# Extra products placed ahead of the value products, and the start's transfers and clearing moved between engines

## The edit

- In a slot TensorE does the weight totals and the v, att, back, up and down products ahead of the value products instead of behind them.
- VectorE reads each of them in the same slot (one slot earlier than before), and GpSimd's normalising and quantising events also move one slot earlier.
- ScalarE sends the first shift rows itself, on a semaphore of its own; SyncE sent them before, behind the weight loads.
- Of the first entry's rows, ScalarE sends the highest part of q; SyncE sends the highest part of k ahead of the mask and constant rows.
- The value tile v_aug is cleared by VectorE ahead of its slots, where GpSimd did it before.
- The weights are loaded in slots 3 to 10 instead of -7 to 0, the rest of x and ctx in slots 1 and 2 instead of slot 1, and the weights are summed, rounded, clipped and turned up to 9 slots later. The statistics of the next pair move two slots later.

```diff
@@ -151,18 +151,19 @@
 
         PE_ENTRY = {"shift0": -3, "shift1": 1, "att": 10, "back": 12, "y_turn": 17, "up0": 19, "up1": 21,
                     "h_turn": 27, "down": 30}
-        DVE_ENTRY = {"nm0": 3 - AHEAD, "nm1": 7 - AHEAD, "att": 11, "back": 13, "y_max": 15, "silu0": 20, "silu1": 22,
-                     "h_max0": 23, "h_max1": 24, "down": 31}
-        POOL_ENTRY = {"y": 13, "y_quant": 15, "h_quant": 24}
+        DVE_ENTRY = {"nm0": 3 - AHEAD, "nm1": 7 - AHEAD, "att": 10, "back": 12, "y_max": 14, "silu0": 19, "silu1": 21,
+                     "h_max0": 22, "h_max1": 23, "down": 30}
+        POOL_ENTRY = {"y": 12, "y_quant": 14, "h_quant": 23}
         PE_PAIR = {"k": -10, "q": -9}
-        DVE_PAIR = {"stats": -14}
+        DVE_PAIR = {"stats": -12}
         ACT_PAIR = {"k": -10, "q": -9, "hi_k": -9, "hi_q": -8, "mid_k": -8, "mid_q": -7}
-        POOL_PAIR = {"xn": -14, "mask_k": -10, "mask_q": -9, "rest_k": -9, "rest_q": -8, "low_k": -8, "low_q": -7}
+        POOL_PAIR = {"xn": -12, "mask_k": -10, "mask_q": -9, "rest_k": -9, "rest_q": -8, "low_k": -8, "low_q": -7}
         ROWS_AT = -8
-        V_PE, V_DVE = -7, -6
-        W_AT = {"w_sum1": 1, "w_sum2": 3, "w_total": 5, "w_round1": 7, "w_round2": 8, "w_clip1": 8, "w_clip2": 9,
-                "w_turn1": 12, "w_turn2": 14}
-        W_DVE = {"w_total": 6}
+        V_AT = -7
+        X_REST_AT, WEIGHTS_AT = 1, 3
+        W_AT = {"w_sum1": 8, "w_sum2": 12, "w_total": 13, "w_round1": 14, "w_round2": 15, "w_clip1": 15, "w_clip2": 16,
+                "w_turn1": 17, "w_turn2": 20}
+        W_DVE = {"w_total": 13}
         LAST = U * (B - 1) + 32
 
         def of_entry(table, s):
@@ -174,20 +175,20 @@
         def of_weights(s, table=W_AT):
             return [(w, 0) for w, at in table.items() if s == at]
 
-        def of_v(at, first, s):
-            return [("v", p) for p in range(PAIRS) if s == (2 * U * p + at if p else first)]
+        def of_v(s):
+            return [("v", p) for p in range(PAIRS) if s == (2 * U * p + V_AT if p else -1)]
 
         def pe_events(s):
-            return of_weights(s) + of_pair(PE_PAIR, s) + of_v(V_PE, -1, s) + of_entry(PE_ENTRY, s)
+            return of_weights(s) + of_pair(PE_PAIR, s) + of_v(s) + of_entry(PE_ENTRY, s)
 
         def dve_events(s):
-            return of_entry(DVE_ENTRY, s) + of_weights(s, W_DVE) + of_v(V_DVE, 0, s) + of_pair(DVE_PAIR, s)
+            return of_entry(DVE_ENTRY, s) + of_weights(s, W_DVE) + of_v(s) + of_pair(DVE_PAIR, s)
 
         def act_events(s):
             return of_weights(s) + of_entry(PE_ENTRY, s) + of_pair(ACT_PAIR, s)
 
         def pool_events(s):
-            return of_weights(s) + of_entry(POOL_ENTRY, s) + of_v(V_DVE, 0, s) + of_pair(POOL_PAIR, s)
+            return of_weights(s) + of_entry(POOL_ENTRY, s) + of_v(s) + of_pair(POOL_PAIR, s)
 
 
         MIX = ("h_turn",)
@@ -261,12 +262,11 @@
 
 
             first = slice(0, T)
+            sp.wait_ge(S["first_hi"], 1)
+            part_to_rows(sp, 1, 0, 0, first, S["entry0_rows"])
             sp.wait_ge(S["aug_set0"], 2)
             sp.wait_ge(S["dve_consts"], 2)
             aug_to_rows(0, first, S["entry0_rows"])
-            for o in (1, 0):
-                sp.wait_ge(S["first_hi"], 2 - o)
-                part_to_rows(sp, o, 0, 0, first, S["entry0_rows"])
             sp.wait_ge(S["first_mid"], 1)
             part_to_rows(sp, 1, 0, 1, first, S["entry0_rows"])
             sp.wait_ge(S["first_low"], 1)
@@ -306,7 +306,7 @@
 
             for s in range(-AHEAD, LAST):
                 for what, b in of_entry(PE_ENTRY, s):
-                    if what in ("shift0", "shift1"):
+                    if what in ("shift0", "shift1") and (what, b) != ("shift0", 0):
                         send_shift(b, int(what[-1]))
                 for p in range(1, PAIRS):
                     at = s - (2 * U * p - AHEAD + ROWS_AT)
@@ -318,10 +318,11 @@
                         aug_to_rows(p, slice(0, 2 * T), aug_rows[p])
                     if 0 <= at < 2 * PARTS:
                         pair_part(p, at)
-                if s + AHEAD < 2 * PIECES:
-                    load_weights(s + AHEAD)
-                if s + AHEAD == 2 * PIECES:
+                if 0 <= s - WEIGHTS_AT < 2 * PIECES:
+                    load_weights(s - WEIGHTS_AT)
+                if s == X_REST_AT:
                     sp.dma_start(x_sb[:, 4:B, :], x[4:B].rearrange("b c t -> c b t")).then_inc(S["ld_x_rest"], 16)
+                if s == X_REST_AT + 1:
                     sp.dma_start(c_sb[:, 4:B, :], ctx_in[4:B].rearrange("b c t -> c b t")).then_inc(ld_c[4], 16)
                 for what, b in of_entry(DVE_ENTRY, s):
                     if what == "down":
@@ -419,11 +420,6 @@
             v = sel[:, U * HD:O_COLS].rearrange("p (i j) -> p i j", i=2)
             nc.gpsimd.affine_select(out=v, in_=v, compare_op=ALU.not_equal, fill=1.0, base=-HD,
                                     pattern=[[-16, 2], [-32, 4]], channel_multiplier=1).then_inc(S["consts"], 1)
-            for i in range(2):
-                link(nc.gpsimd.memset(v_aug[:, i], 0.0))
-                ins = nc.gpsimd.memset(v_aug[:, i, 16:16 + V_LEN].rearrange("s (n d) -> s n d", d=VH)[:, :, HD:HD + 1], 1.0)
-                ins.then_inc(S["v_clear"], 1)
-
             def pair_normalise(p):
                 pool.wait_ge(S["ln_stats"], p + 2)
                 if p == 1:
@@ -526,7 +522,7 @@
             first_part(1, 1)
             first_part(0, 1)
 
-            for k, done in ((1, "first_mid"), (2, "first_low")):
+            for k, done in enumerate(("first_hi", "first_mid", "first_low")):
                 act.wait_ge(S[done], 2)
                 for g, by in enumerate(SEGMENTS):
                     if by[0] == k:
@@ -595,10 +591,15 @@
                     nc.scalar.activation(dst, src, ACT.Copy, bias=-ROUND).then_inc(S["w_copied"], 1)
 
             def copy_shift(b, half):
-                if b >= 1:
-                    act.wait_ge(S["shift_in"], 16 * (2 * b - 1 + half))
+                if b == 1 and half == 0:
+                    act.wait_ge(S["shift0_in"], 16)
+                elif b >= 1:
+                    act.wait_ge(S["shift_in"], 16 * (2 * b - 2 + half))
                 nc.scalar.activation(negm[:, half, :], ps_pv[0:NM, SHIFT_COL:SHIFT_COL + T // 2].bitcast(BF16),
                                      ACT.Copy).then_inc(S["shift_out"], 1)
+                if b == 0 and half == 0:
+                    act.wait_ge(S["shift_out"], 1)
+                    act.dma_start(rows[SHIFT_ROW::2 * STEP, 0, 0:UQ, 0, 0:T], negm[:, 0, :]).then_inc(S["shift0_in"], 16)
 
             for s in range(-AHEAD, LAST):
                 if 0 <= s < SLOTS:
@@ -738,6 +739,11 @@
             turn_projection(2)
             dve.wait_ge(S["mask_turned"], 1)
             nc.vector.tensor_copy(mask_t[:].rearrange("s b c -> s (b c)"), turn_bank["mask"][:, 0:B * DC]).then_inc(S["positions"], 1)
+            for i in range(2):
+                link(nc.vector.memset(v_aug[:, i], 0.0))
+                ins = nc.vector.memset(v_aug[:, i, 16:16 + V_LEN].rearrange("s (n d) -> s n d", d=VH)[:, :, HD:HD + 1], 1.0)
+                ins.then_inc(S["v_clear"], 1)
+
             def pair_stats(p):
                 dve.wait_ge(S["ld_x2"] if p == 1 else S["ld_x_rest"], 16)
                 dve.wait_ge(S["xn_ready"], p + 1)
@@ -1065,7 +1071,10 @@
             for s in range(-AHEAD, LAST):
                 if 0 <= s < SLOTS:
                     if s % UQ == 0:
-                        pe.wait_ge(S["shift_in"], 16 * (s // UQ + 1))
+                        if s == 0:
+                            pe.wait_ge(S["shift0_in"], 16)
+                        else:
+                            pe.wait_ge(S["shift_in"], 16 * (s // UQ))
                     to_exp = take_exp(("exp", s))
                     for c in range(DC):
                         exp_scores(to_exp, s, 0, c)
@@ -1076,31 +1085,33 @@
                     for c in range(DC):
                         max_scores(to_max[0], s + AHEAD, 0, c)
                         max_scores(to_max[1], s + AHEAD, 1, c)
+
+                for what, i in pe_events(s):
+                    if what == "w_total":
+                        weight_totals()
+                    if what == "v":
+                        project(what, i, take_vec(("v", i))).then_inc(S["vec_full"], 1)
+                    if what == "att":
+                        gather_heads(i)
+                    if what == "back":
+                        turn_back(i)
+                    if what in ("up0", "up1"):
+                        up(i, int(what[-1]))
+                    if what == "down":
+                        down(i)
                 if 2 <= s < SLOTS + 2:
                     attend(s // 2 - 1, s % 2)
                 for what, i in pe_events(s):
-                    if what == "w_total":
-                        weight_totals()
                     if what in ("w_turn1", "w_turn2"):
```

(12 more changed lines are left out.)

## The computation

```python
def attention(target, source, mask):        # target = layernorm(x), 8 entries of (128, 256); 16 heads of size 8
    q, k, v = Wq @ target + bq, Wk @ source + bk, Wv @ source + bv
    dot = einsum('bhdt,bhds->bhts', q, k) / sqrt(8)
    m = mask_t * mask_s
    dot = m * dot - (1.0 - m) * 1e6
    return einsum('bhts,bhds->bhdt', softmax(dot, -1) * m, v)

def ffn(x, W1, W2):                          # W1 (1024, 256), W2 (256, 1024)
    # activations quantised per row (max |x| / 127), weights to -1, 0, 1 times mean |w|
    return bitlinear(silu(bitlinear(x, W1)), W2)

x = x + tanh(g_xattn) * attention(layernorm(x), ctx, mask)
x = x + tanh(g_ffn) * ffn(layernorm(x), W1, W2)
```

## The kernel as it stood

| | before |
|---|---|
| device time, median of 3 (lowest to highest) | 251.2 us (250.31 to 253.68) |
| the profiled execution's own time, its span | 253.48 us, 250.9 us |
| TensorE matmul (PE) busy | 164.7 us (66%), 1403 instructions |
| VectorE (DVE) busy | 148.3 us (59%) |
| ScalarE (ACT) busy | 119.0 us (47%) |
| GpSimd (POOL) busy | 101.4 us (40%) |
| mean granted TensorE clock, share of full speed | 0.838 |
| row maxima, L769 | 82.2 us busy, 128 of 685 ns; 63.7 us of idle time ahead of them |
| exponentials, L611 | 64.8 us busy, 64 of 1015 ns |
| value products, L994 | 46.9 us busy, 512 matmuls |
| DMA traffic | 15.61 MB, mean 62 GB/s |

### Its profile

The page is one execution under the profiler, slowest core; times in us unless marked ns, Lnnn a source line. Parts: engine busy times, 40 slices in busy tenths (PEclk is TensorE's granted clock), DMA queues, the critical chain, the costliest instruction groups (busy, mean ns, idle before and its releaser), DMA issues.

```text
span 250.9 us, 4099 instructions
## 1 busy us (share of the span) xinstructions
PE 164.7 (66%) x1403; PEld 73.3 (29%) x1403; DVE 148.3 (59%) x336; ACT 119.0 (47%) x168; POOL 101.4 (40%) x190
## 2 busy tenths in 40 slices
PE   2533558849678578775769878756975759773513
PEld 1300232314342322342325233422341315251311
DVE  5529817746786656858693547675677562526130
ACT  2330027978378845534566434453455555631301
POOL 4489625514155802613289023502250260445340
PEclk9999995797999977979995558995699997967575
DMA  5555696980006341000525210000000000000000
GB/s 164 106 167 110 178 258 182 252 168 0 5 13 76 93 123 44 3 3 1 65 45 150 66 44 21 3 3 3 21 5 1 5 25 3 21 0 21 0 22 21
DMA packets 18936, 15.61 MB, mean 62 GB/s; under 512 B 2226, under 2 KB 18628, under 8 KB 18916
## 3 DMA queue, kind: packets, MB, share of 16 engines
q1 hardware_dynamic: 17472, 14.63, 24.2%
q10 hardware_dynamic: 1444, 0.72, 1.0%
HBM read 5.65 MB, written 1.05 MB: 27 GB/s over the span
## 4 chain that ended last, share of the span: by engine, by line
PE 32%; DVE 29%; SPq 13%; issue 10%; DMA 5%; ACT 4%; POOL 4%; POOLq 1%; ACTq 0%; DVEq 0%
DVE nmx L769 15%; SPq L260 8%; PE ps_exp L973 5%; PE ps_max L965 5%; PE ps_max L1043 4%; PE ps_max L1061 4%; DMA rows<-negm 4%; PE ps_max L1005 4%; PE ps_pv L994 3%; DVE hs L831 3%; DVE hb L826 3%; PE ps_exp L1051 2%; DVE x_sb L838 1%; DMA probs<-in_mask_Bx1x_fk 1%; ACT probs L611 1%
## 5 line engine op out<-in xcount | busy, mean ns | idle before, releaser
L769 DVE TENSOR_REDUCE nmx<-ps_max 128x2 f32<-128x512 f32 x128 | 82.2, 685 | 63.7 <-PE ps_max L965 63.7
L611 ACT ACTIVATE probs<-ps_exp 128x1024 f32<-128x1024 f32 x64 | 64.8, 1015 | 43.7 <-PE ps_exp L973 43.5
L994 PE MATMUL ps_pv<-probs,v_aug 128*32 128x256 f32 x512 | 46.9, 443 | 7.0 <-ACT yT L645 3.2
L965 PE MATMUL ps_max<-rows 64*128 64x256 bf16 x256 | 30.2, 320 | 15.7 <-DVE nmx L769 7.3
L973 PE MATMUL ps_exp<-rows 64*128 64x256 bf16 x256 | 28.9, 310 | 6.7 <-DMA rows<-negm 5.7
L353 POOL TENSOR_SCALAR rstd<-mv 128x1 f32<-128x1 f32 (+1 forms) x13 | 3.2, 244 | 64.4 <-DVE mv L817 50.5
L965 PEld LDWEIGHTS ps_max<-rows 64*128 64x128 bf16 x256 | 12.5, 106 | 26.4 <-DVE nmx L769 9.6
L1043 PE MATMUL ps_max<-w1T,yT 128*128 128x512 bf16 x32 | 13.4, 518 | 10.0 <-DVE x_sb L812 5.2
L600 ACT ACTIVATE negm<-ps_pv 32x256 bf16<-32x256 bf16 x16 | 5.9, 369 | 29.1 <-PE ps_pv L1025 29.1
L826 DVE SCALAR_TENSOR_TENSOR hb<-hb,ps_max 128x512 f32<-128x512 f32 x16 | 10.9, 678 | 13.9 <-ACT hb L653 13.9
L994 PEld LDWEIGHTS ps_pv<-probs,v_aug 128*32 128x32 f32 x512 | 11.1, 115 | 24.4 <-issue 17.0
(11 more groups left out here) (125 smaller groups left out, 240.4 us busy)
## 6 DMA issues: line engine op xcount, KB each, us to landing
rows<-parts SPq DMA_DIRECT2D x36, 128.0 KB, 2.4
w_nat<-in_L_ffn_W SPq DMA_DIRECT2D x8, 256.0 KB, 4.9
rows<-parts SPq DMA_DIRECT2D x21, 64.0 KB, 2.1
out<-x_sb SPq DMA_DIRECT2D x8, 128.0 KB, 1.7
mask_b<-in_mask_Bx1x_fk SPq DMA_DIRECT2D x1, 768.0 KB, 4.8
rows<-aug_m SPq DMA_DIRECT2D x6, 128.0 KB, 5.0
rows<-aug_s SPq DMA_DIRECT2D x6, 128.0 KB, 4.8
x_sb<-in_x SPq DMA_DIRECT2D x1, 512.0 KB, 5.3
```

The lines of the kernel that those rows point to most:

```text
L611: nc.scalar.activation(probs[:, s % PROBS, :], ps_exp[:, exp_at[("exp", s)] % 2, :], ACT.Exp).then_inc(S["exp_done"], 1)
L769: nc.vector.tensor_reduce(nmx[:, b % 2, :, u // UQ * U + hh * UQ + u % UQ], ps_max[:, at % VEC, :].rearrange("t (c s) -> t c s", c=DC), AX ...
L965: ins = nc.tensor.matmul(bank[:, c * T:(c + 1) * T], at_rows(0, b, h)[:, c * 128:(c + 1) * 128], at_rows(1, b, h), start=True, stop=True)
L994: ins = nc.tensor.matmul(ps_pv[32 * j:32 * j + 32, 0:T], v_aug[:, b // 2 % 2, v0:v0 + 32], probs[:, g % PROBS, o:o + T], start=(half == 0 ...
```

## On the chip

Faster: a run takes 7.1% less time than it did.

The kernel after took 236.17 us in the median of 4 runs (232.7 to 237.88), the kernel before 252.25 us beside it. The ratio is 0.929, with a 95% interval of 0.913 to 0.946: 7% faster. The profiled execution took 237.88 us, the slowest of the four, with a span of 235.8 us. Ratios in this document are of fast runs alone, those at most 1.5% above their kernel's fastest, and two runs of the kernel after are not among them, the profiled one included, so its profile shows a little more time than is usual for it.

What follows compares the result with a forecast made beforehand. Bounds: the first exponential slot's late shift rows, and TensorE's waits for ps_max banks that VectorE reads one slot late. 251 less 6 (start) and 18 (waits) plus 5 (clock) gives 232 us, range 222 to 243.

Steps and rivals of the forecast that it cites:

- The start: Up to the first exponential slot: shift rows sent earlier, split no longer slowed by clearing; 7 us earlier, 6 kept.
- The first exponential slot: At the start of the kernel: claimed to begin near 29 us, 7 us earlier, after 3 to 4 us of transfer.
- The copy of the shifts: ScalarE's copy before it sends the first shift rows: claimed to end near 25 us.
- the weight loads among the rows of the second pair: Loads now sent amid these rows: might take some of the start's 7 us, so 6 were kept.
- The bank waits: From 58 to 208 us, TensorE waits for ps_max banks held by late reads: 18 of about 25 us gained.
- The clock: TensorE's granted clock: busier TensorE was claimed to lower it, giving back 5 us.
- two stretches of the kernel before: Price of a low clock: 130 ns a matmul at 0.66 against 95 ns at 0.94.
- The tail: Last entry, from about 209 to 251 us: a chain through all engines, claimed to stay.

## Review

### Why the prediction was right or wrong

**The main cause of the gain is that VectorE reads each extra product in the slot in which it is made.** The kernel after took 236.2 us against 252.3 (ratio 0.929). With only the order of the products and of their reads changed, and the start as before, the kernel took 231.5 us (ratio 0.920). With the reads alone put back one slot later, the kernel after took 286.9 us (1.140); with both put back, 257.7 us (1.016); with the products alone put back behind the value products, it took 235.7 us (0.937), no change. GpSimd's events that need the results moved together with the reads in all of these. The three banks of ps_max explain it: two go to the row maxima in each slot, and one to an extra product. If that one is read only after the next slot's maxima, its bank can still be held when its next turn comes, and TensorE and VectorE wait for each other in turn. VectorE's waits for the scores of the maxima show it: 46.6 us between 56 and 213 us in the kernel before, 6.9 us between 56 and 196 us with the order alone changed.

**Total and range: right, partly by luck, as errors cancel.** 232 us was forecast, with 222 to 243 as the range; 236.2 us was measured. The sum was 6 us for the start and 18 for the waits, less 5 for the clock. In the profiled executions the start gave 4.2 us, the waits about 8, and the clock gave about 3 instead of taking 5.

**The start, forecast as 6 us: nearly right until slot 8, then missed.** The first exponential slot was forecast near 29 us and started at 31.1, against 36.2 before; 4.2 us of this were left at slot 8. The copy of the shifts ended at 24.73 us, near the 25 of the forecast, but the sum left out that TensorE's projections of v and of the next pair's k, 4 us, stand ahead of the first exponential slot: they ran until 31.1 us, and the slot started then without waiting for the transfer. The step that failed behind slot 8 is that at most a microsecond would be lost to the weight loads among the rows of the second pair. Between slots 8 and 24 the late weight work (loads, sums, rounding, turning) took time back: with all of it in its slots of before, and everything else as after, slot 24 came at 88.1 us where it came at 96.2, and the kernel took 228.9 us. Its ratio is 0.908 (0.896 to 0.920) against 0.929 (0.913 to 0.946) of the kernel after, some 5 to 7 us; the intervals overlap by a little, and the 8.1 us at slot 24, read between the slowest execution of the one (237.9 us) and the fastest of the other (226.1 us), show where they come from. The prediction had thought of the loads alone. A run in which only the loads moved back reached slot 8 no earlier (51.7 against 51.9 us) but was 4.2 us shorter between slots 8 and 24, and there TensorE's idle time was 6.3 us instead of 10 to 11. The sums, roundings and turnings themselves had moved from slots 1 to 14 into slots 8 to 20, and ScalarE's busy time between slots 8 and 24 rose from 28.2 to 33.7 us. With them back as well, these slots took 4.5 us less again, all of it in TensorE's busy time (33.8 to 29.2 us, granted clock 0.87 to 1.00) and none in its idle time; that the late sums are what lowered the clock is not shown by one execution of each.

**The bank waits, forecast as 18 of 25 us: right in mechanism, too large in size.** With the order alone changed, TensorE's idle time between slots 8 and 63 fell by 11.4 us, from 40.0 to 28.6; in the kernel after it fell by 5.1 us by the records, and by about 8 with the missing matmuls counted. The rest did not vanish but changed its form: the wait of VectorE for ScalarE's tanh rose (from 3.1 us in one piece to 18.6 us in 12 with the order alone changed), and the turning back still waited 8.2 us for the silu product, since that product itself now comes late in its slot.

**The clock, forecast as a loss of 5 us: wrong in sign.** The step was that a busier TensorE lowers its clock. Before, the two parts of the stretch from slot 8 to 63 stood at a granted clock of 0.88 and 0.84, with TensorE busy for 120.3 of 160.3 us (75%). With the order alone changed they stood at 0.95 and 0.92, with 111.1 of 139.7 us (80%); with the reads one slot later at 0.68 and 0.73, with 138.0 of 196.9 us (70%). The kernel that waited most had the lowest clock, and this holds roughly over all eight kernels: between slots 8 and 63, 29 to 35 us of idle time went with a mean clock of 0.88 to 0.95, 40 and 43 us with 0.85 and 0.80, and 59 us with 0.72. With the order alone changed the same matmuls took 9.2 us less, where 5 more had been forecast. In the kernel after the clock stood at 0.87 and 0.89 and the recorded busy time fell by 5.8 us, to 114.5; 7 matmuls of the up products are missing from it, some 3 us by the mean of the 17 recorded, so the fall was about 3 us, an estimate. The prediction took two stretches of the kernel before, one at 0.66 and one at 0.94, and read the price of the low clock rightly, but had no row that showed activity to be its cause.

The Trainium skill, in "TensorE: Matmul & The Clock Gate", Part 1, says that "the default state is throttled, and activity releases the throttle". The order of these three kernels agrees with it. The busy share alone does not order every stretch: between slots 8 and 24 TensorE was busy for 76% of the time at 0.88 in the kernel before and for 77% at 0.73 in the one with the order put back. The profile does not show for any single fall of the clock what set it off.

**The tail, forecast as unchanged: right.** From slot 63 to the end it was 34.5 us before and 34.5 us after.

**What the sum should have been.** In the profiled executions: 4.2 us at slot 8, 0.7 us lost again up to slot 24 and 11.6 us gained from there to slot 63, 15.1 us together. By the terms of the forecast this is 4.2 us of the start, about 8 of waits and about 3 of busy time, the last two with an estimate for the missing matmuls. The order alone gains 20.6 us between slots 8 and 63, the kernel after 10.9 and, with all weight work in its slots of before, 22.7 (160.3 - 137.6), so the late weight work accounts for the difference, by one profile of each.

What stays open: how much of the late weight work's cost is the loads in SyncE's order and how much the sums and turnings on ScalarE, as loads and work back together were measured, and loads alone, but the work alone cannot run ahead of late loads. Open too is how much of the busy time that differs between kernels is chance between executions, as each kernel has one profile. The clearing by VectorE was not tried alone, nor VectorE's reads without GpSimd's events.

### What to carry to other kernels

When a few banks rotate, the reader's place in the order matters more than the producer's: read the odd product before the next round of regular ones, or it takes one of their banks. A load or a preparation that is moved away from one wait needs a place where neither its queue nor its engine stands ahead of something urgent; look at what follows it in both. A gap in TensorE's work may be paid twice, once as the wait and again as a lower clock, so waits that a change removes may be worth more than their length (here 11.4 us of waits came with 9.2 us of busy time). A transfer that is sent earlier gains only until the engine that waits for it has work of its own to do first.

### What the runs showed that was not expected

**A small VectorE instruction lasted until GpSimd's large one had ended.** In the kernel before, a cast of 128x16 elements on VectorE that takes 0.17 us elsewhere took 1.75 us while GpSimd cleared the value tile. Timeline of the kernel before:

```profile
24.76 1.85 POOL L423 MEMSET v_aug<- 128x2080 f32 x1
...
24.89 1.75 DVE L784 CAST nm<-nm_rest 128x16 bf16<-128x16 f32 x1
```

They end at 26.61 and 26.64 us. The kernel after removed this case and met it again a little later, with GpSimd's masking of k and q. Its timeline:

```profile
32.85 1.27 POOL L386 TENSOR_TENSOR qk<-qk,mask_b 128x512 f32<-128x512 f32 x1 [1.41 <-DMA mask_b<-in_mask_Bx1x_fk]
...
33.45 0.69 DVE L788 CAST nm<-nmx 128x16 bf16<-128x16 f32 x1
...
34.46 1.26 POOL L386 TENSOR_TENSOR qk<-qk,mask_b 128x512 f32<-128x512 f32 x1 [0.34 <-ACT qk L545]
...
34.60 1.15 DVE L791 TENSOR_TENSOR nm<-nm_rest,nm 128x16 bf16<-128x16 f32 x1
```

The cast ends at 34.14 and the subtraction at 35.75 us, each 0.02 to 0.03 us after GpSimd's instruction (34.12 and 35.72). The Trainium skill, in "SBUF — State Buffer", Terms, describes a port pair shared by VectorE and GpSimd that is held for the whole instruction while the loser fully blocks; the three ends agree with it.

**An order that gives nothing in one setting costs 29 us in another.** The products ahead of the value products changed nothing with reads in the same slot (236.2 and 235.7 us), but with late reads they cost 29 us (286.9 against 257.7 us).
